# Quantiser scales of a feed-forward loop: constant columns as floors, and one scaling and one reciprocal for three pairs of values

**Trace summary.** The page is one execution under the profiler, slowest core; times in us unless marked ns, Lnnn a source line. Parts: engine busy times, 40 slices in busy tenths (PEclk is TensorE's granted clock), DMA queues, the critical chain, the costliest instruction groups (busy, mean ns, idle before and its releaser), DMA issues. The chain is left out here.

```text
span 717.4 us, 11917 instructions
## 1 busy us (share of the span) xinstructions
PE 576.1 (80%) x2920; PEld 397.1 (55%) x2920; DVE 584.9 (82%) x1744; ACT 450.6 (63%) x1013; POOL 419.4 (58%) x394
## 2 busy tenths in 40 slices
PE   2898997599999999999999999106767767777775
PEld 1676775466677767667777677004444444444443
DVE  7897999576888776788786788428999999999996
ACT  3587887455456555556555553128788788888884
POOL 5885000677777777777777750067665655566520
PEclk8799999599999999999999999655555555555555
DMA  8899771114643334433334422558999999999962
GB/s 238 290 322 375 213 225 42 45 26 143 206 144 107 107 108 167 140 119 108 107 115 160 143 86 92 183 71 141 282 287 283 282 268 279 278 278 292 278 154 116
DMA packets 54833, 130.89 MB, mean 182 GB/s; under 512 B 15678, under 2 KB 15678, under 8 KB 52376
## 3 DMA queue, kind: packets, MB, share of 16 engines
q1 hardware_dynamic: 31528, 86.64, 33.7%
q0 software_dynamic: 23280, 43.99, 29.0%
HBM read 87.41 MB, written 43.54 MB: 183 GB/s over the span
## 5 line engine op out<-in xcount | busy, mean ns | idle before, releaser
L889 PE MATMUL bank_pair<-Whi,xThi 128*128 128x512 f32 x320 | 133.2, 416 | 7.2 <-DVE vbuf L1233 7.1
L556 POOL DMA_INDIRECT ssrc<-src_table,gather_i x80 | 87.1, 1088 | 88.2 <-DMA src_table<-src_tab 63.0
L890 PE MATMUL bank_pair<-Wlo,xThi 128*128 128x512 f32 x320 | 126.5, 395 | 0.0
L703 ACT ACTIVATE xThi<-bank_pair 128x512 fp32r<-128x512 f32 x80 | 47.5, 594 | 104.4 <-PE bank_pair L871 104.4
L561 POOL DMA_INDIRECT sdst<-dst_table,gather_i x80 | 87.5, 1093 | 24.4 <-issue 24.4
L893 PE MATMUL bank_pair<-Whi,xTlo 128*128 128x512 f32 x320 | 86.3, 392 | 0.0
L956 PE MATMUL bank_pair<-identF,vbuf 128*128 128x128 f32 x160 | 39.3, 427 | 43.2 <-ACT vbuf L770 43.2
L889 PEld LDWEIGHTS bank_pair<-Whi,xThi 128*128 128x128 f32 x320 | 60.9, 190 | 21.1 <-issue 7.6
L893 PEld LDWEIGHTS bank_pair<-Whi,xTlo 128*128 128x128 f32 x320 | 60.6, 189 | 12.9
L890 PEld LDWEIGHTS bank_pair<-Wlo,xThi 128*128 128x128 f32 x320 | 61.2, 191 | 10.4
L1170 DVE TENSOR_TENSOR xTlo<-bank_pair,xThi 128x512 fp32r<-128x512 f32 x80 | 54.8, 685 | 13.7 <-ACT xThi L703 13.6
(11 more groups left out here) (277 smaller groups left out, 1385.7 us busy)
## 6 DMA issues: line engine op xcount, KB each, us to landing
x_in<-in_x SPq DMA_DIRECT2D x54, 512.0 KB, 5.1
edge_rows<-row SPq DMA_DIRECT2D x19, 1064.0 KB, 4.1
out<-prod SPq DMA_DIRECT2D x39, 512.0 KB, 5.6
xg<-in_x SPq DMA_DIRECT2D x15, 512.0 KB, 6.8
row<-in_x SPq DMA_DIRECT2D x9, 512.0 KB, 7.3
ssrc<-src_table,gather_i POOLq DMA_INDIRECT x80
sdst<-dst_table,gather_i POOLq DMA_INDIRECT x80
Wsb<-in_L_gnn_Ws SPq DMA_DIRECT2D x4, 256.0 KB, 6.9
```

What stands on the lines that cost most here:

```text
L556: gp.indirect_dma_start(ssrc[:, b, r, :], None, src_table, bass.IndirectOffsetOnAxis(ap=gather_i[:, G, 1, r:r + 1], axis=0), bounds_check= ...
L889: pe.matmul(ps[:], hi, Whi[:, c, :], start=(c == 0), stop=False)
L890: pe.matmul(ps[:], hi, Wlo[:, c, :], start=False, stop=False)
```

**Timings so far.**

| what | value |
|---|---|
| time, median of 3 runs | 721.84 us (721.6 to 722.01) |
| time of the profiled execution | 719.17 us |
| its span | 717.4 us |
| VectorE busy, 560 to 680 us | 114.07 us of 120 |
| ScalarE busy, 560 to 680 us | 99.68 us of 120 |
| TensorE matmul busy, 560 to 680 us | 87.12 us of 120 |
| granted TensorE clock, 560 to 680 us | 0.50 |
| one turn, from the absolute maximum that starts at 599.76 us to that at 605.32 us | 5.56 us |
| mean of one, 540 to 700 us: L1380 floor, L1381 reciprocal, L1382 sdn, L1384 scale | 0.169, 0.166, 0.212, 0.168 us |
| mean of one: L1402 reciprocal, L1403 floor, L1405 reciprocal, L1406 sup, L1408 scale | 0.153, 0.138, 0.166, 0.201, 0.185 us |
| mean of one: L1374 h1, L1377 h2, L1379 hidden maximum | 0.223, 0.238, 0.286 us |
| one subtraction of the mean (L1370), two a pair | 0.482 to 0.513 us |

**Task.**

```python
x = x + gnn(layernorm(x), ...)            # not touched by the change
x = x + ffn(layernorm(x))                 # the feed-forward part, 10,000 rows of 512

def bitlinear(x, w):                      # w is ternary times w_scale
    x_scale = 127.0 / clip(max(abs(x), axis=-1, keepdims=True), 1e-5, None)
    x_q = clip(round(x * x_scale), -128.0, 127.0) / x_scale
    return einsum('bsi,oi->bso', x_q, w_q)

def ffn(x, w_up, w_down):                 # 512 -> 64 -> 512
    h = relu(bitlinear(x, w_up))
    h = clip(round(h), -128.0, 127.0)
    return bitlinear(h, w_down)
```

**Modification.** The working copy of the data (`yc`) and the hidden values (`hid2`) get one more column each, which holds a constant, so that the maximum over the longer row has its floor. The maxima of pair s and of pair s-2 and the standard deviation of pair s-1 lie side by side in `top`; one scaling acts on the two maxima, one reciprocal on all three. The scale of the relu (`sup`) of pair s-1 is made one turn later than before. The order of VectorE's program within a turn changes with it, as the diff shows.

```diff
--- before.py
+++ after.py
@@ -30,6 +30,7 @@
 MAGIC = 1.5 * 2.0 ** 23
 LN_EPS = 1e-5
 Q_EPS = 1e-5
+YC_MIN = Q_EPS * LN_EPS ** 0.5
 QMAX = 127.0
 
 
@@ -126,8 +127,9 @@
         magicN = sb("magicN", [P, 1])
         onesB = sb("onesB", [P, P], BF16)
 
-        Wsb = sb("Wsb", [P, C, H, DH])
-        awb = sb("awb", [P, H, 2 * DH])
+        wide = sb("wide", [P, (C + 2) * D])
+        Wsb = wide[:, 0:C * D].rearrange("p (c h d) -> p c h d", c=C, h=H)
+        awb = wide[:, C * D:(C + 2) * D].rearrange("p (h d) -> p h d", h=H)
         wbb = sb("wbb", [P, D])
         abb = sb("abb", [P, H])
         prod = sb("prod", [P, C, H, DH])
@@ -234,13 +236,16 @@
         sqsum = sb("sqsum", [P, YS, 2])
         rowsum = sb("rowsum", [P, 2, GR])
         fixsum = sb("fixsum", [P, 1])
-        std = sb("std", [P, YS, 2])
         qT = sb("qT", [P, 2, D], BF16)
-        qv = sb("qv", [P, YS, 8, 2])
+        top = sb("top", [P, 2, 3, 2])
+        inv = sb("inv", [P, 2, 3, 2])
+        sup = sb("sup", [P, 2, 2])
+        sdn = sb("sdn", [P, 2, 2])
         hid = sb("hid", [P, 2, F])
-        hid2 = sb("hid2", [P, 2, 2, F])
-        iota_i = hid2[:, 0, :, :].rearrange("p k f -> p (k f)").bitcast(I32)
-        ones = hid2[:, 1, :, :].rearrange("p k f -> p (k f)")[:, 0:NB]
+        hid2 = sb("hid2", [P, 2, 2, F + 1])
+        spare = hid2[:].rearrange("p a k f -> p (a k f)")
+        iota_i = spare[:, 0:P].bitcast(I32)
+        ones = spare[:, P:P + NB]
         hq = sb("hq", [P, 2, 2, P])
         hqT = sb("hqT", [F, 2, 2 * P], BF16)
 
@@ -344,7 +349,7 @@
         rows_v = rows[0:P * ET, :].rearrange("(p t) w -> p t w", t=ET)
         block = ctx.enter_context(nc.Block())
 
-        AMAX, RSTD, IA2, QSC, SUP, A3, X2, SDN = range(8)
+        UP, DOWN, STD = range(3)
         HLAG, OLAG = 2, 3
         counts = misc_ps[1][:, 256:256 + NB]
         off_ps = misc_ps[1][:, 384:385]
@@ -367,12 +372,16 @@
                     row[:, 0, :, :].rearrange("p r w -> p (r w)"))[a // 3]
             return home[:, a % 3 * 2 * RW:(a % 3 + 1) * 2 * RW].rearrange("p (k w) -> p k w", k=2)
 
+        YW = D + 4
+        yc_all = wide[:, 0:4 * YW].rearrange("p (t w) -> p t w", w=YW)
+
         def yc_tile(b, k):
 
-            return Wsb[:, 2 * b + k, :, :].rearrange("p h d -> p (h d)")
+            return yc_all[:, 2 * b + k, 0:D]
 
         def yc_pair(b):
-            return Wsb[:, 2 * b:2 * b + 2, :, :].rearrange("p k h d -> p k (h d)")
+
+            return yc_all[:, 2 * b:2 * b + 2, 0:D + 1]
 
         def x_slot(t):
 
@@ -765,10 +774,10 @@
                 q0, a0, q1, a1, q2 = s, m % YS, s - 1, (m - 1) % YS, s - HLAG
 
                 if on(q1):
-                    act.wait_ge(qs_ready, q1 + 1)
+                    act.wait_ge(qs_ready, 2 * q1 + 1)
                     for k in range(2):
                         act.activation(qm_tile(a1 % 2, k), yc_tile(a1 % 2, k), ACT.Copy, bias=MAGIC,
-                                       scale=qv[:, a1, QSC, k:k + 1]).then_inc(qm_ready[k], 1)
+                                       scale=inv[:, a1 % 2, UP, k:k + 1]).then_inc(qm_ready[k], 1)
                 if on(q0):
                     act.wait_ge(rg_got[a0 % FS], 32 * behind(s, 0, FS, i, m) + 32)
                     for k in range(2):
@@ -776,7 +785,7 @@
                                              accum_out=sqsum[:, a0, k:k + 1])
                     ins.then_inc(sq_done, 1)
                     act.wait_ge(sq_done, q0 + 1)
-                    act.activation(std[:, a0, :], sqsum[:, a0, :], ACT.Sqrt, bias=epsT[:], scale=1.0 / D).then_inc(std_ready, 1)
+                    act.activation(top[:, (a0 + 1) % 2, STD, :], sqsum[:, a0, :], ACT.Sqrt, bias=epsT[:], scale=1.0 / D).then_inc(std_ready, 1)
                 if on(q1):
                     act.wait_ge(qt_ready, 2 * q1 + 2)
                     wait(act, up_done, q1)
@@ -787,10 +796,11 @@
                     act.activation(hqT[:, m % 2, :], ht_ps[0:F, 0:2 * P], ACT.Copy, bias=-MAGIC).then_inc(ht_copied, 1)
                 if on(q1):
                     act.wait_ge(up_done, q1 + 1)
+                    act.wait_ge(qs_ready, 2 * q1 + 4)
                     wait(act, h1_ready, q1)
                     for k in range(2):
                         ins = act.activation(hid[:, k, :], up_ps[:, k * F:(k + 1) * F], ACT.Relu,
-                                             scale=qv[:, a1, SUP, k:k + 1])
+                                             scale=sup[:, a1 % 2, k:k + 1])
                     ins.then_inc(relu_ready, 1)
 
             for s in range(YS):
@@ -993,6 +1003,7 @@
             ve.memset(epsT[:], LN_EPS)
             ve.memset(magicN[:], -MAGIC)
             ve.memset(mrun[:], 0.0)
+            ve.memset(top[:], 1.0)
             ve.memset(den[:], 0.0)
             ve.memset(wc[:], 0.0)
             ve.memset(hq[:], 0.0)
@@ -1354,13 +1365,11 @@
                 def on(q):
                     return not isinstance(q, int) or 0 <= q < NQ
 
-                def val(a, k):
-                    return qv[:, a, k, :]
-
                 q0, q2, q3 = s, s - HLAG, s - OLAG
                 a0, a2, a3 = m % YS, (m - HLAG) % YS, (m - OLAG) % YS
                 y0 = y_pair(a0)
-                h1, h2 = hid2[:, 0, :, :], hid2[:, 1, :, :]
+                h1, h2 = hid2[:, 0, :, 0:F], hid2[:, 1, :, 0:F]
+                t, v = top[:, m % 2, :, :], inv[:, m % 2, :, :]
                 mk = {}
 
                 if on(q0):
@@ -1374,43 +1383,40 @@
                     ve.tensor_scalar(h1, hid[:], QMAX, MAGIC, ALU.min, ALU.add).then_inc(h1_ready, 1)
                 if on(q2):
                     ve.wait_ge(h1_ready, q2 + 1)
-                    mk["h2"] = ch.mark(ve.tensor_scalar(h2, h1, MAGIC, None, ALU.subtract))
-                    ch.need(mk["h2"])
-                    ch.link(ve.tensor_reduce(val(a2, A3), h2, AX.X, ALU.max))
-                    ch.link(ve.tensor_scalar(val(a2, A3), val(a2, A3), Q_EPS, None, ALU.max))
-                    mk["ia3"] = ch.mark(ve.reciprocal(val(a2, X2), val(a2, A3)))
-                    ch.mark(ve.tensor_scalar(val(a2, SDN), val(a2, A3), qsc[:, 1:2], None, ALU.mult))
-                    ch.need(mk["ia3"])
-                    ch.link(ve.tensor_scalar(val(a2, X2), val(a2, X2), QMAX, None, ALU.mult))
-                    wait(ve, ht_ready, q2 - 1)
-                    for k in range(2):
-                        ins = ve.tensor_scalar(hq[:, a2 % 2, k, 0:F], h2[:, k, :], qv[:, a2, X2, k:k + 1], MAGIC, ALU.mult, ALU.add)
-                    ins.then_inc(h_ready, 1)
+                    ch.link(ve.tensor_scalar(h2, h1, MAGIC, None, ALU.subtract))
+                    mk["a3"] = ch.mark(ve.tensor_reduce(t[:, DOWN, :], hid2[:, 1, :, :], AX.X, ALU.max))
                 if on(q0):
                     ve.wait_ge(y_ready, q0 + 1)
-                    mk["amax"] = ch.mark(ve.tensor_reduce(val(a0, AMAX), yc_pair(a0 % 2), AX.X, ALU.max, apply_absolute_value=True))
+                    mk["a2"] = ch.mark(ve.tensor_reduce(t[:, UP, :], yc_pair(a0 % 2), AX.X, ALU.max, apply_absolute_value=True))
+                if on(q0) or on(q2):
+                    wait(ve, std_ready, min(s, NQ) if isinstance(s, int) else s)
+                    ch.need(mk["a2"] if on(q0) else mk["a3"])
+                    ch.link(ve.tensor_scalar(t[:, UP:DOWN + 1, :], t[:, UP:DOWN + 1, :], 1.0 / QMAX, None, ALU.mult))
+                    ve.reciprocal(v, t).then_inc(qs_ready, 1)
+                    ve.wait_ge(qs_ready, 2 * s + 1)
+                    ve.scalar_tensor_tensor(sup[:, (m - 1) % 2, :], top[:, (m - 1) % 2, UP, :], wsc[:, 0:1], v[:, STD, :],
+                                            ALU.mult, ALU.mult).then_inc(qs_ready, 1)
                 if on(q3):
                     ve.wait_ge(dn_done, q3 + 1)
                     wait(ve, o_out[a3 % 2], 16 * behind(s, OLAG, 2, i, m))
                     for k in range(2):
-                        ins = ve.scalar_tensor_tensor(o_tile(a3 % 2, k), dn_ps[a3 % 2][:, k, :], qv[:, a3, SDN, k:k + 1],
+                        ins = ve.scalar_tensor_tensor(o_tile(a3 % 2, k), dn_ps[a3 % 2][:, k, :], sdn[:, a3 % 2, k:k + 1],
                                                       y_pair(a3)[:, k, 0:D], ALU.mult, ALU.add)
                     ins.then_inc(o_ready, 1)
-                if on(q0):
-                    ve.wait_ge(std_ready, q0 + 1)
-                    ch.need(mk["amax"])
-                    ch.mark(ve.reciprocal(val(a0, RSTD), std[:, a0, :]))
-                    mk["a2"] = ch.mark(ve.scalar_tensor_tensor(val(a0, AMAX), std[:, a0, :], Q_EPS, val(a0, AMAX), ALU.mult, ALU.max))
-                    ch.need(mk["a2"])
-                    mk["ia2"] = ch.mark(ve.reciprocal(val(a0, IA2), val(a0, AMAX)))
-                    ch.mark(ve.scalar_tensor_tensor(val(a0, SUP), val(a0, AMAX), qsc[:, 0:1], val(a0, RSTD), ALU.mult, ALU.mult))
-                    ch.need(mk["ia2"])
```

(14 more changed lines are left out.)

**Effect.** The edit cost 2.8% of the run time.

The changed kernel takes 742.36 us (median of 4 runs, 741.4 to 743.58) against 721.72 us in the runs beside it: the ratio is 1.0285, with a 95% interval of 1.0246 to 1.0324. That is 20.6 us slower. The profiled execution has a span of 739.8 us, 22.4 us more than the 717.4 us of before.

A forecast was written before the change was run, and what follows sets the result against it. VectorE was taken to set the feed-forward pace at 5.56 us a pair; with late hq, 4.2 us plus 1.74 us back make 5.94 us, 0.38 more, 15 us over 40 pairs: 737 us, range 730 to 747 us.

The forecast's parts named there:

- the ring: Feed-forward loop: late hq makes one turn a serial loop over VectorE, TensorE and ScalarE, 5.94 us against 5.56.
- The idle time of VectorE: Feed-forward loop, behind hq: only sdn and mean subtraction, about 1 us, fill 1.74 us; VectorE idle for the rest.
- way back: From hq's end through hidden transposes, up product and relu on TensorE and ScalarE to the next h1: 1.74 us.
- the filling: VectorE's work behind hq while it waits for the relu: sdn and the subtraction of the mean, about 1 us.
- The length of the ring: Feed-forward turn: 5.94 us against 5.56, so 0.38 us a pair more, 15 us over 40 pairs.
- VectorE's part: From h1 through absolute maximum, scaling, reciprocal, sup and outputs to the end of hq: together 4.2 us.
- The saving of the merging: Five small operations and some waits taken off VectorE: some 0.45 us a pair, 18 us, if nothing else moves.

**Why the prediction was right, and where its terms were off.**

**The loss is a ring over three engines, closed by moving hq.** The prediction said that the operation that writes hq, moved from ahead of the absolute maximum and the outputs to behind them, would put the way hq, hidden transposes, up product, relu, next h1 in series with VectorE's own work. The kernel took 742.4 us against 721.7 us. With hq alone put back ahead of the outputs and every merged operation kept, it took 712.6 us; the kernel before with hq alone moved behind the outputs took 745.9 us. One run takes the cause away, the other has it alone, and both moved as the ring says. The merging did not ask for so late a place: a merged reciprocal forces hq behind the absolute maximum, and with hq there, directly behind the merged operations, h1 to the end of hq took 2.95 us and the ring, 4.85 us, was shorter than a turn. The loss came from the further step, behind the outputs (1.32 us).

**Data do not close the ring; order does.** The relu of pair s-1 needs nothing from hq of pair s-2. It waits because the up product stands behind the hidden transposes in TensorE's program. After the change the transposes start 0.06 us after hq's end, and the up product 0.48 us behind them, although its input had been ready 1.1 us before. With the up product and the relu put ahead, and VectorE's program as changed, the kernel took 721.8 us. The Trainium skill, page "PSUM — Partial Sum Buffer", section "Engine vs sequencer instructions", states that the queues of ScalarE and VectorE are strict FIFO and that matmuls start and complete in program order; for TensorE the traces agree: where the hidden transposes stand ahead of the up product, it starts only after them, 0.48 us behind their start in the changed kernel.

**The idle time of VectorE was met in size, in part by luck.** Forecast were 1.74 us of way back with about 1 us of sdn and subtractions to fill it, so 0.74 us idle a turn. Measured were 14.0 us over 19 turns, 0.74 us as the mean. In undisturbed turns the wait was 0.81 to 0.84 us: the way back was 1.90 us and the filling 1.1 us, each a little longer than forecast. The mean is lower because in some turns VectorE already stood idle ahead of the subtractions (2.4 us in all over the same 19 turns).

**The length of the ring was forecast too short.** Forecast: 5.94 us, 0.38 us over 5.56, 15 us in all, 737 us. Measured: 6.17 us in an undisturbed turn and 6.26 us as the mean of 35 turns, against a mean of 5.71 before, so 0.55 us a turn; the medians of the kernels differ by 20.6 us. VectorE's part was put at 4.2 us and took 4.27 to 4.38; the way back was put at 1.74 us and took 1.90. Most of this last difference is a term that the prediction put at nothing. The changed relu waits for one more semaphore, that of its scale `sup` (`act.wait_ge(qs_ready, 2 * q1 + 4)` in the diff), although `sup` itself was ready some 3 us before. From the start of the up product to the start of the relu it took 0.80 us in the 32 turns of the changed kernel that lie in its loop, but 0.67 us in those written out ahead of the loop (505.51 to 506.18), and 0.67 us in the kernel before with hq moved late, where the product also ran straight behind the transposes. So the transposes are not what made it longer. That the added wait did is the likely reading; 0.13 us in 32 turns would be 4 us of the loss, by this estimate, but no run took this wait away alone. The other part of the miss is that one turn of 5.56 us stood for all of them, before and after.

**The saving of the merging was forecast too large.** Forecast were 0.45 us a pair, 18 us, if nothing else moved. With the ring opened by the early hq, the kernel took 712.6 us, 9.3 us under before, and 5.47 us a turn against 5.71: 0.24 us. An undisturbed turn took 5.23 us then against 5.54 to 5.56 before, so 0.32 us; the rest went in turns longer than that, which exceed the undisturbed one by 0.24 us on average instead of 0.17, and no run says why. What was forecast too large is the estimate from the means of small operations. In the stream, an operation that the next one needs costs its duration and a hand-over (0.17 us of scaling are 0.21 us from start to start), while independent ones overlap (a reciprocal of 0.17 us took 0.09 us). The change removed some of the overlapped ones too, and its absolute maximum, now followed by something that needs it, takes 1.24 us to the next start instead of 1.13.

**What the merging did right.** A reciprocal of 6 elements a partition took 0.19 us and one of 2 elements 0.15 to 0.17 us; an absolute maximum over 1026 elements took 1.21 us, as over 1024. So the constant column is nearly free and one wide small operation costs about as much as one narrow one. The Trainium skill, page "VectorE: DVE Perf Modes", section "The TRN2 errata — SBUF-src ops pay a fixed extra latency per instruction", gives a measured fixed term of about 150 cycles at 0.96 GHz, an estimate of 0.156 us for an operation with hardly any data; this case's rows agree roughly: of the nine small operations before, with 2 elements a partition each, five took 0.15 to 0.17 us and the others from 0.14 to 0.21 us.

**What to carry to other kernels.**

When operations are merged, the merged one can start only when the last of its inputs is there, and all that hung on the earliest result moves back with it, but it need not move further than that. So before counting saved instructions, take the result that another engine waits for and walk from it through the programs of the other engines, in their order and not by data alone, back to the first engine; if that walk and the engine's own work in between are longer than a turn, the turn becomes that sum. Here the better of the two places tried for hq was right behind the reciprocal and `sup`, ahead of the outputs that nobody in the ring waited for: 712.6 us instead of 742.4.

**What the runs showed of the hardware.**

From the start of the up product to the start of the relu that reads it, it took 0.64 to 0.68 us in all 40 turns of the two kernels whose relu waits for the product and for h1, whether the product started straight behind transposes (0.67) or after idle time (0.65). In the four kernels whose relu waits for the semaphore of its scale too, it took 0.77 to 0.81 us in the 32 turns inside the loop, although that scale had long been written, and 0.64 to 0.67 us in the eight written out around the loop, where the value waited for is a constant. The granted clock was 0.50 on both sides of the step (500 to 525 and 525 to 545 us). So a wait that is already fulfilled seems to cost about 0.13 us on the way of this ring; no run added or removed this wait alone.

The reordering of TensorE and ScalarE that opens the ring closes a shorter one of its own, of 5.66 us, over two engines that had seemed to have slack: down product, transposes, their eviction qT, up product, relu, eviction hqT. With it, ScalarE is busy for 100.4 us and TensorE for 85.3 us of the 120 us between 560 and 680 us, neither is full, and the turn takes 5.68 us as the mean.
